# Where ScalarE copies the turned strips, and where scan inputs, one scan product and one normalisation stand in slots 12 and 15

## The edit

ScalarE's copy of the turned strip s-2 moves from the head of slot s+1 into slot s, ahead of that slot's exponential. In slot 12 the two halves of the scan inputs are set apart on ScalarE (one early, one after the copy of the transposed probabilities) and on VectorE (both behind a normalisation, the second behind the residual as well), and GpSimd's `own_lines` moves from slot 11 (`NORM2_SLOT + 1`) to slot 12, behind that slot's subtraction. The first scan product goes from place 3 of slot 12 to a new place 4 at its end; the products behind it move up by one place, and place 2 of slot 15 is added. In slot 15 VectorE normalises strip 13 between the two halves of the mask and maxima, not after both.

```diff
--- before.py
+++ after.py
@@ -353,7 +353,7 @@
         PIECES = [scan_pieces(CHUNKS, CHUNK, [(0, 4), (4, 8)], False), scan_pieces(CHUNKS, CHUNK, SCAN_GROUPS, True)]
 
         SCAN_FROM = SLOTS - 4
-        SCAN_AT = [(SCAN_FROM, 3)] + [(s, k) for s in (SLOTS - 3, SLOTS - 2) for k in range(4)]
+        SCAN_AT = [(SCAN_FROM, 4)] + [(SLOTS - 3, k) for k in range(1, 4)] + [(SLOTS - 2, k) for k in range(4)] + [(LAST, 2)]
         TAIL_PIECES = range(len(SCAN_AT), len(PIECES[0]))
         NORM2_SLOT = STRIPS + 2
 
@@ -682,6 +682,8 @@
                 if s >= 2:
                     turn(s - 2)
                 job_slot(s, "end")
+                for k in pieces_at(s, 4):
+                    scan_product(0, k)
                 if POWER_SLOT <= s < POWER_SLOT + len(ROUNDS):
                     power_round(s - POWER_SLOT)
 
@@ -841,11 +843,8 @@
             for s in range(SLOTS):
                 for g in groups_at(s):
                     windows(g)
-                if s >= 3:
-                    ot_copy(s - 3)
                 if s == SCAN_FROM:
                     scan_inputs(0, 0, HALF)
-                    scan_inputs(0, HALF, H)
                 for m in pairs_at(s)[:-1]:
                     v_copy(m)
                 if s + 1 < SLOTS:
@@ -856,7 +855,11 @@
                     v_copy(m)
                 if s >= 1:
                     pt_copy(s - 1)
+                if s == SCAN_FROM:
+                    scan_inputs(0, HALF, H)
                 job_slot(s, "late")
+                if 2 <= s < LAST:
+                    ot_copy(s - 2)
                 for g in halves(s):
                     exps(s, g)
                 if s == SCAN_FROM + 1:
@@ -1062,22 +1065,27 @@
                     for p in pieces_at(s, 1):
                         scan_sum(0, p)
                     maxima(s, g)
-                if s == SCAN_FROM:
-                    scan_inputs(0, 0, HALF)
-                    scan_inputs(0, HALF, H)
+                    if s == LAST and g == 0:
+                        normalize_heads(s - 2)
                 if s == SCAN_FROM + 1:
                     gains(0)
                     moments2(1, 0)
                 for p in pieces_at(s, 2):
                     scan_sum(0, p)
-                if s >= 2:
+                if 2 <= s < LAST:
                     normalize_heads(s - 2)
+                if s == SCAN_FROM:
+                    scan_inputs(0, 0, HALF)
                 for p in pieces_at(s, 3):
                     scan_sum(0, p)
                 job_slot(s, "early")
                 job_slot(s, "mid")
                 if s >= 3:
                     add_residual(s - 3)
+                if s == SCAN_FROM:
+                    scan_inputs(0, HALF, H)
+                for p in pieces_at(s, 4):
+                    scan_sum(0, p)
                 job_slot(s, "late")
                 job_slot(s, "end")
                 if 4 <= s < SCAN_FROM and s % 2 == 0:
```

## The computation

```python
x = x + attention(group_norm(x))     # 8 heads of depth 32; keys and values: the 3x3 window around each pixel
x = x + scans(group_norm(x))         # columns + rows + diagonal + antidiagonal

def attention(x):                    # window: patches of x and their offsets (98 channels)
    q = einsum('bxyc,chd->bxyhd', x, Wq) + bq
    k = einsum('bxykc,chd->bxykhd', window(x), Wk) + bk
    v = einsum('bxykc,chd->bxykhd', window(x), Wv) + bv
    attn = softmax(einsum('bxyhd,bxykhd->bxyhk', q, k) / sqrt(32))
    return einsum('bxyhd,hdc->bxyc', einsum('bxyhk,bxykhd->bxyhd', attn, v), Wo) + bo

def step(h, xt):                     # one scan along a line of 32 pixels, h starts at 0
    h = h @ A + Bv * xt
    return h, Cv * h + (Dv + res) * xt
```

## Where the time went without the edit

| | |
|---|---|
| time, median of 3 runs | 118.69 us (118.54 to 118.75) |
| the profiled execution's own time | 118.46 us |
| its span, slowest core | 116.9 us (all cores 116.5 to 116.9) |
| TensorE busy with matmuls | 104.6 us, 89% of the span |
| VectorE, ScalarE, GpSimd busy | 73.0 us (62%), 64.4 us (55%), 44.1 us (38%) |
| granted TensorE clock, mean of the cores | 0.992 to 0.997 |
| chain of work that ended last | TensorE 68%, ScalarE 9%, VectorE 8%, no visible wait 6%, DMA 4% |

### Profiler output for the unedited kernel

How to read it: one execution, slowest core, us unless ns; L and a number is a source line. 1 busy time by engine, 2 the same in 40 slices (tenths; PEclk the granted TensorE clock), 3 DMA queues, 4 the chain that set the end, 5 groups by cost and what they waited for, 6 DMA issues and landing times.

```text
span 116.9 us, 3985 instructions; the slowest of 8 cores (116.5 to 116.9 us)
## 1 busy us (share of the span) xinstructions
PE 104.6 (89%) x1613; PEld 85.4 (73%) x1613; DVE 73.0 (62%) x181; ACT 64.4 (55%) x133; POOL 44.1 (38%) x53
## 2 busy tenths in 40 slices
PE   6999999797899985999979999799995999899980
PEld 6898767587688864867867887476984789579960
DVE  0445660635769769364855669696855678976870
ACT  0163859276653653667475669609064443795851
POOL 7009499503030456211203059021305005767840
PEclk9999999999999999999999999999999999999998
DMA  3752001424420033000331043203020000000033
GB/s 80 172 126 87 0 6 42 138 58 93 112 61 6 13 97 101 0 6 0 89 109 39 22 115 106 51 7 92 13 80 0 0 11 0 0 0 8 0 135 135
DMA packets 10164, 6.45 MB, mean 55 GB/s; under 512 B 1337, under 2 KB 9913, under 8 KB 10146
## 3 DMA queue, kind: packets, MB, share of 16 engines
q1 hardware_dynamic: 10002, 6.00, 19.1%
q10 hardware_dynamic: 144, 0.20, 0.6%
HBM read 1.36 MB, written 0.79 MB: 18 GB/s over the span
## 4 chain that ended last, share of the span: by engine, by line
PE 68%; ACT 9%; DVE 8%; issue 6%; DMA 4%; DVEq 2%; SPq 1%; POOL 0%; ACTq 0%
PE qt_ps L467 8%; PE v_ps L478 8%; PE pt_ps L615 6%; PE scan_ps L601 5%; PE op_ps L526 5%; PE op_ps L502 5%; PE score_ps L457 5%; PE job_ps L547 5%; PE pt_ps L489 4%; DMA v_sb<-v_tok 4%; PE score_ps L601 4%; PE qt_ps L601 2%; PE scan_ps L547 2%; ACT v_tok L746 2%; PE qt_ps L512 2%
## 5 line engine op out<-in xcount | busy, mean ns | idle before, releaser
L1131 POOL TENSOR_TENSOR probs<-probs,mx 128x480 f32<-128x480 f32 (+1 forms) x17 | 16.0, 943 | 49.2 <-DVE mx L903 49.2
L897 DVE TENSOR_TENSOR probs<-score_ps,fixed_in 128x480 f32<-128x480 f32 (+1 forms) x17 | 10.6, 623 | 9.4 <-PE score_ps L457 9.4
L737 ACT ACTIVATE q_sb<-qt_ps 128x256 f32<-128x256 f32 x16 | 6.2, 387 | 16.4 <-PE qt_ps L467 16.4
L467 PE MATMUL qt_ps<-xp,weights 99*128 99x128 f32 x64 | 12.0, 310 | 2.5 <-ACT ot_sb L761 2.5
L478 PE MATMUL v_ps<-weights,xw 99*120 99x256 f32 (+1 forms) x48 | 12.5, 384 | 0.1
L746 ACT ACTIVATE v_tok<-v_ps 120x512 f32<-120x512 f32 (+1 forms) x12 | 7.1, 595 | 9.1 <-PE v_ps L478 6.5
L467 PEld LDWEIGHTS qt_ps<-xp,weights 99*128 99x128 f32 x64 | 9.0, 189 | 4.3 <-ACT ot_sb L761 3.1
L502 PE MATMUL op_ps<-v_sb,pt_sb 128*32 128x66 f32 x480 | 10.1, 223 | 1.5 <-issue 0.8
L903 DVE TENSOR_REDUCE mx<-probs 128x8 f32<-128x480 f32 (+1 forms) x17 | 10.6, 622 | 0.5
L502 PEld LDWEIGHTS op_ps<-v_sb,pt_sb 128*32 128x32 f32 x480 | 7.7, 108 | 4.4 <-issue 3.5
L457 PE MATMUL score_ps<-k_bd,q_sb 64*32 64x120 f32 x512 | 10.6, 270 | 0.0
(11 more groups left out here) (138 smaller groups left out, 211.7 us busy)
## 6 DMA issues: line engine op xcount, KB each, us to landing
v_sb<-v_tok SPq DMA_DIRECT2D x24, 123.8 KB, 2.6
out<-by_token SPq DMA_DIRECT2D x4, 192.0 KB, 2.0
v_sb<-v_tok SPq DMA_DIRECT2D x8, 82.5 KB
by_token<-in_x SPq DMA_DIRECT2D x1, 384.0 KB, 3.8
v_sb<-v_tok SPq DMA_DIRECT2D x8, 41.2 KB
weights<-in_weights SPq DMA_DIRECT2D x1, 297.0 KB
by_token<-in_x ACTq DMA_DIRECT2D x1, 192.0 KB, 3.2
by_token<-in_x SPq DMA_DIRECT2D x1, 192.0 KB, 3.9
```

Of the source, the lines that this page charges most:

```text
L467: done = nc.tensor.matmul(dst, wq[:, P * hg:P * hg + P], src, start=True, stop=True)
L897: nc.vector.tensor_tensor(by_bank(probs[:, s % 2, heads_of(g), 0:NK], g), scores_of(g), by_bank(mask[:, heads_of(g)], g), ALU.add)\
L1131: nc.gpsimd.tensor_tensor(scores, scores, mx[:, s % 2, heads_of(g)].unsqueeze(2).broadcast_to(list(scores.shape)), ALU.subtract)\
```

## A guess before measuring

The prediction took in-order TensorE as the bound: idle time removed at queries, slot 12 and slot 15, 2.5 + 0.9 + 0.6 = 4.0 us, less 0.8 us for next waits, gave 115.5 us, between 114.4 and 117.2.

## On the chip

The kernel now needs 3.6% less time.

The changed kernel takes 114.33 us (median of 4 runs, 114.30 to 114.42) against 118.68 us for the kernel before: a ratio of 0.9636, 95% interval 0.9619 to 0.9652, or 4.35 us. The forecast was 115.5 us, between 114.4 and 117.2.

The account below looks back on a forecast made before the run.

Parts of the forecast that it names:

- the 0.8 us that the prediction took off: Whole kernel: some freed TensorE time runs into the next wait; 0.8 us subtracted from the gain, an estimate.
- the 4.0 us counted: Whole kernel: TensorE idle time removed at the queries, slot 12 and slot 15, 2.5 + 0.9 + 0.6 = 4.0 us.
- The waits of the query matmuls for the copy: Four places where queries wait for ScalarE's copy of the turned strip from the same PSUM bank: all go, 2.5 us.
- The price of the later exponential: ScalarE's exponential comes some 0.4 us later behind the copy; transposes read it far later, so nothing counted.
- Slot 12, counted as 0.9 us: First scan product waits 0.81 us for VectorE's input; projection and turn fill the wait in the new order: 0.9 us.
- slot 15, counted as 0.6 us: Projection idles 1.32 us; normalisation some 0.6 us earlier, a scan product of 0.66 us fills the rest: 0.6 us.
- the three waits that were named: Next waits taking up freed time: value transfers, second softmax half in slot 15, VectorE in slot 13; together 0.8 us.
- the way to the other side: ScalarE waits for each turn, delaying exponentials and copies; slot 15's second half delays the tail: about 119.2 us; slower 0.06.

## Review

### Why the prediction was wrong

The direction and the main places were right; the time came out 1.17 us below the 115.5 us forecast, and 0.07 us below the range. The main cause of the gain is the place of ScalarE's copy of the turned strip: moved alone, it took the kernel from 118.64 to 115.79 us, 2.85 of the 4.35 us. The second, 1.46 us beside it, is mainly that no scan product stands waiting for its inputs ahead of slot 13's scores any more. The step that failed is the 0.8 us that the prediction took off for freed time running into the next wait: taken one after the other, the copy and the rest brought 2.85 + 1.46 us, more than the 4.0 us counted, and nothing was left to take off.

- The waits of the query matmuls for the copy, counted as 2.5 us: right in mechanism, 0.35 us too small. The four slots in which TensorE's queries had waited became 0.51, 0.41, 1.36 and 0.33 us shorter, 2.61 us in all, and the copy alone brought 2.85 us in time. In the longest of them the strip had been turned at 43.64 us and was copied at 45.70 us, after a window copy that waited for VectorE. The Trainium skill states in "PSUM — Partial Sum Buffer", section "Engine vs sequencer instructions", that ScalarE's queue is strict FIFO; the trace agrees, by these 2.06 us in which the copy stood ready behind other instructions (timeline of the kernel before):

```profile
43.26 0.38 PE L512 MATMUL qt_ps<-fixed_in,o_sb 128*128 128x128 f32 x2
...
45.18 0.61 ACT L727 ACTIVATE xw<-xp 99x480 f32<-99x480 f32 x1 [1.44 <-DVE xp L943]
```

- The price of the later exponential, counted as nothing: wrong by about 0.5 us, in one slot. In slot 15 TensorE waited 0.44 us for an exponential that stood behind the copy. With the turned copy in its old place the stretch from slot 15's scores to the group statistics of the second image, which follow that slot, took 9.53 us, in the changed kernel 10.06 us, and with the copy behind the exponential 9.55 us.
- Slot 12, counted as 0.9 us for a scan product that waits for its input, and slot 15, counted as 0.6 us for an earlier normalisation and a product of 0.66 us in TensorE's idle time: the sum of 1.5 us is what they brought beside the turned copy, 115.79 - 114.33 = 1.46 us, but that is partly luck, since it came in other shares. The reordering of slot 12 with the second product left ahead of slot 13's scores brought only 0.52 us (115.79 to 115.27 us), since that product then waited 0.92 us for the second half of the inputs: the wait moved on instead of going. Freeing that place brought about 0.89 us more (115.27 to 114.38 us, with the last product at the end of slot 14 and the normalisation moved up). To move that product on into slot 15's idle time brought nothing beyond the noise (114.38 to 114.33 us): it takes 0.89 us there, not 0.66, and at the end of slot 14 it had covered the wait for the exponential. The earlier normalisation brought nothing beside the turned copy: put back, 114.09 us, no difference shown, and the projection follows its scores after 3.26 us either way. Without the turned copy the two edits of slot 15 had brought it 0.42 us nearer (3.17 to 2.75 us); the wait for the exponential took that back.
- The allowance of 0.8 us for gains that run into the next wait, the step that failed. A loss there is: alone, the turned copy brings 2.85 us and the edits of slots 12 and 15 bring 2.17 us, together 4.35 us, so 0.67 us is lost. Of this the traces show about 0.4 us, on every core, between slot 15's scores and the group statistics, where the late exponential stands. But the 1.5 us counted for slots 12 and 15 is no more than what remains of their 2.17 us beside the turned copy: the loss was out of the 4.0 us already when 0.8 us was taken off. Of the three waits that were named, the transfer of values cost TensorE 0.3 us in slot 10 of the changed kernel's slowest core, less than the 0.6 us before; the normalisation of slot 13 shows no wait of TensorE's of that size; and the second half of the softmax in slot 15, pushed back by the normalisation, costs 0.31 us in the trace (10.06 us to the group statistics, 9.75 us with the normalisation put back), but the 2.17 and the 1.46 us were measured with that edit in place.
- Of the way to the other side, late exponentials behind a wait for the turn and a second half of slot 15 that is pushed back: both were real in slot 15, with 0.44 us and 0.31 us, and small against the gain; the tail behind the statistics stayed at 21.1 us.

Without the 0.8 us the same sum gives 118.69 - 4.0 = 114.7 us, 0.4 us from the measured time; nearly all of that is the query waits, counted 0.35 us too low.

What stays open: the rest of the 0.67 us, some 0.25 us, that the traces don't show as a loss. 0.37 us of the 2.17 us of slots 12 and 15 alone came in slots that this kernel doesn't change, and the waits for transfers of values differ from core to core, so scatter of that size is likely, but it was not measured by itself. Which of the moves in slot 12 (ScalarE's, VectorE's, GpSimd's) brings the 0.52 us was not divided.

### What to carry to other kernels

When an engine that executes in order releases a shared PSUM bank for the engine that bounds the kernel, put that release as soon as its input is ready, ahead of instructions that can wait for a third engine; the waits of the bounding engine in the trace gave the gain nearly whole here (2.5 us of waits, 2.85 us gained). When a consumer is moved because its input is late, look at which instruction takes its place in the queue: here the next scan product inherited the wait, and most of the gain came only when that one too left the place ahead of the scores. Take an allowance for the next wait only with a row that shows which engine will be late and by how much. Where a copy is put ahead of another instruction, look in every slot at who reads what that instruction makes: here TensorE waited for the later exponential in one slot of sixteen, and that cost 0.4 to 0.5 us.

### What the runs showed of the hardware

Nothing of the hardware was unexpected. The granted clock was 0.992 to 0.997 of full speed (mean of a core) before and 0.992 to 1.000 after, and TensorE's matmuls took 23.61 us in the windows from slot 12 to the statistics in both kernels, so the whole difference of 1.33 us there (26.25 and 24.92 us) is idle time.
